# Twice as many early row gathers in a four-layer graph network, and six instead of seven gathers per unit in layer 0

### Which function is being tuned?

```python
def _L0_gnn_ref(nodes, edges, globals_, senders, receivers, We_kernel, We_bias, ...):
    sent = jnp.take(nodes, senders, axis=0)
    edge_feat = mish(sent + edges @ We_kernel + We_bias)
    aggr = jax.ops.segment_sum(edge_feat, receivers, num_segments=num_nodes)
    ...
def _L1_gnn_ref(x, edge_index, edge_attr, u, batch, W1, b1, W2, b2):
    row = edge_index[0]
    seg_sum = jax.ops.segment_sum(edge_attr, row, num_segments=N)
    seg_max = jax.ops.segment_max(edge_attr, row, num_segments=N)
    ...
edge_index = jnp.stack([src, dst])
x = _layernorm(x + _L0_gnn_ref(x, edge_attr_16, L0_gnn_globals_, src, dst, ...), axis=-1)
x = _layernorm(x + _L1_gnn_ref(x, edge_index, edge_attr_32, L1_gnn_u, batch0, ...), axis=-1)
...
```

### What was edited?

The early gathers become two tiles per unit, 202 in all, and each writes straight into its place in `early_x`. Their row numbers are taken from the resident `src_i`, whose load now goes first. GpSimd issues 8 of them while the keys load, 116 in the histogram, 6 while the starts are computed, and the remaining 72 at the head of the sort, ahead of its marks and sends. The ring of buffers, VectorE's copies of row numbers and ScalarE's copies out of the ring in the histogram are gone. In `edges01` GpSimd issues six gathers per unit, and ScalarE's copy moves two tiles in place of one.

```diff
+EARLY_LOAD, EARLY_HIST, EARLY_STARTS, EARLY_ALL = 8, 124, 130, 2 * UNITS
...
-        early_x = sb("early_x", [P, UNITS, D], F32, early_ctx)
+        early_x = sb("early_x", [P, UNITS, 2, D], F32, early_ctx)
+        early_got = early_ctx.enter_context(nc.semaphore("early_got"))
...
+        def early_gathers(pool, first, last):
+
+            for n in range(first, last):
+                unit, half = n // 2, n % 2
+                col = half * (TILES // 2) + unit * TPC
+                pool.indirect_dma_start(early_x[:, unit, half, :], None, a["x"],
+                                        bass.IndirectOffsetOnAxis(src_i[:, col:col + 1], 0)).then_inc(early_got, 16)
...
+                    sp.dma_start(src_i[:, :], a["src_rows"]).then_inc(rows_in, 16)
                     sp.dma_start(consts[:, :], a["consts"]).then_inc(loaded, 16)
...
-                    sp.dma_start(src_i[:, :], a["src_rows"]).then_inc(loaded, 16)
...
+                @block.gpsimd
+                def _(pool):
+                    pool.wait_ge(rows_in, 16)
+                    early_gathers(pool, 0, EARLY_LOAD)
...
-                        def index(un):
-                            wait(dve, got[un.s], un.landed_before(1))
-                            dve.tensor_copy(idx[:, un.s], src_i[:, bass.ds(un.n * TPC, 1)]).then_inc(idx_made, 1)
...
-                        pipeline(dve, [(index, 0), (hots, 1)], UNITS, RING)
+                        pipeline(dve, [(hots, 0)], UNITS, RING)
 
                     @block.gpsimd
                     def _(pool):
-                        def gather(un):
-                            wait(pool, idx_made, un.n + 1)
-                            wait(pool, moved, un.n + 1 - RING)
-                            hold(pool)
-                            pool.indirect_dma_start(early[:, un.s, :], None, a["x"],
-                                                    bass.IndirectOffsetOnAxis(idx[:, un.s, 0:1], 0)).then_inc(got[un.s], 16)
-                        pipeline(pool, [(gather, 0)], UNITS, RING)
+                        early_gathers(pool, EARLY_LOAD, EARLY_HIST)
...
-                        def move(un):
-                            wait(act, got[un.s], un.landed(1))
-                            act.copy(early_x[:, bass.ds(un.n, 1), :], early[:, un.s:un.s + 1, :]).then_inc(moved, 1)
-                        pipeline(act, [(distances, 0), (last_hots, 1), (move, 2)], UNITS, RING)
-                        act.wait_ge(moved, UNITS)
+                        pipeline(act, [(distances, 0), (last_hots, 1)], UNITS, RING)
...
+                    if k == 0:
+                        @block.gpsimd
+                        def _(pool):
+                            early_gathers(pool, EARLY_HIST, EARLY_STARTS)
...
                     @block.gpsimd
                     def _(pool):
+                        early_gathers(pool, EARLY_STARTS, EARLY_ALL)
                         pool.wait_ge(inited, 16)
...
+                        pool.wait_ge(early_got, 16 * EARLY_ALL)
...
-                            for q in range(TPC):
+                            for q in range(1, TPC):
                                 for h in range(2):
-                                    if (q, h) == (0, 0):
-                                        continue
                                     pool.indirect_dma_start(sent_x[:, un.s, q, h, :], None, a["x"],
...
-                            wait(pe, got[un.s], un.landed(2 * TPC - 1))
+                            wait(pe, got[un.s], un.landed(2 * (TPC - 1)))
...
-                            wait(act, got[un.s], un.landed_before(2 * TPC - 1))
+                            wait(act, got[un.s], un.landed_before(2 * (TPC - 1)))
...
-                            act.copy(sent_x[:, un.s, 0, 0:1, :], early_x[:, bass.ds(un.n, 1), :]).then_inc(early_moved, 1)
+                            act.copy(sent_x[:, un.s, 0:1], early_x[:, bass.ds(un.n, 1)]).then_inc(early_moved, 1)
```

More of the change, by code:

```diff
@@ L263, in program @@
         dst_sums = sort.enter_context(nc.psum_tensor("dst_sums", [P, 512], F32))[:, 0:BLOCKS]
+        def early_gathers(pool, first, last):
[4 more added lines that the diff above has]
+                                        bass.IndirectOffsetOnAxis(src_i[:, col:col + 1], 0)).then_inc(early_got, 16)
         def load_keys():
-            loaded, split, made = sem("k_loaded"), sem("k_split"), sem("k_made")
+            loaded, split, made, rows_in = sem("k_loaded"), sem("k_split"), sem("k_made"), sem("k_rows")
             with nc.Block() as block:
@@ L281, in _ @@
                     dve.memset(two_col[:, :], 2.0)
-                    dve.wait_ge(loaded, 112)
+                    dve.wait_ge(loaded, 96)
                     for k in range(2):
@@ L306, in source_histogram @@
                 deep = 2 * RING
-                idx = sb("h_idx", [P, RING, 1], I32, ctx)
-                early = sb("h_early", [P, RING, D], F32, ctx)
                 far = sb("h_far", [P, deep, P], BF16, ctx)
-                idx_made, moved, fars, lasts = sem("h_idxs"), sem("h_moved"), sem("h_fars"), sem("h_lasts")
-                got = [sem(f"h_got{s}") for s in range(RING)]
+                fars, lasts = sem("h_fars"), sem("h_lasts")
                 hot_lane = sb("h_lane", [P, deep, TPC, P], BF16, ctx)
```

### What does the profiler show before the change?

How to read it: one execution, slowest core, us unless ns; L and a number is a source line. 1 busy time by engine, 2 the same in 40 slices (tenths; PEclk the granted TensorE clock), 3 DMA queues, 4 the chain that set the end, 5 groups by cost and what they waited for, 6 DMA issues and landing times. The chain is left out here.

```text
span 5223.4 us, 84388 instructions
## 1 busy us (share of the span) xinstructions
PE 3318.1 (64%) x16460; PEld 2117.6 (41%) x16460; DVE 3800.9 (73%) x8727; ACT 1987.8 (38%) x4473; POOL 3646.9 (70%) x3613
## 2 busy tenths in 40 slices
PE   3355555554455555555588888888886566666666
PEld 2355455453233333332244544544444333333333
DVE  8566666665455555555499999999996677777775
ACT  8311111111444444433245455455552344443442
POOL 6677777776777777751377777777763777777774
PEclk9999999999755555555699999999995888888886
DMA  2233333332666666640266666666651555555552
GB/s 50 47 75 77 74 76 76 74 76 60 211 231 226 228 223 226 226 145 22 90 188 186 186 189 188 188 187 186 190 169 47 158 175 170 171 175 170 172 172 77
DMA packets 706799, 764.70 MB, mean 146 GB/s; under 512 B 259197, under 2 KB 538496, under 8 KB 706752
## 3 DMA queue, kind: packets, MB, share of 16 engines
q1 hardware_dynamic: 419424, 396.48, 25.9%
q0 software_dynamic: 121952, 207.85, 14.6%
q10 hardware_dynamic: 165376, 159.86, 8.8%
HBM read 474.29 MB, written 289.52 MB: 146 GB/s over the span
## 5 line engine op out<-in xcount | busy, mean ns | idle before, releaser
L1573 POOL DMA_INDIRECT e_kv<-kv_tab,e_idx x808 | 908.9, 1125 | 367.0 <-issue 195.6
L1768 POOL DMA_INDIRECT e_bg<-b_tab,e_idx x808 | 827.6, 1024 | 257.9 <-issue 226.2
L608 POOL DMA_INDIRECT rec_s<-r_rec,r_place_i x808 | 822.5, 1018 | 248.0 <-issue 226.0
L1338 POOL DMA_INDIRECT e_x<-in_x,e_idx x707 | 734.5, 1039 | 237.1 <-issue 203.9
L570 PE MATMUL r_got<-r_seen,r_hot_t 128*128 128x25 f32 x1616 | 379.5, 388 | 450.7 <-issue 322.9
L570 PEld LDWEIGHTS r_got<-r_seen,r_hot_t 128*128 128x128 f32 x1616 | 359.7, 328 | 466.8 <-issue 324.7
L512 DVE SCALAR_TENSOR_TENSOR r_junk<-r_row,key,consts 128x128 bf16<-128x128 int32 x808 | 237.9, 350 | 346.4 <-DMA r_row<-in_src_flat 346.4
L1851 DVE SCALAR_TENSOR_TENSOR e_bg<-e_wd,weight_s,e_bg 128x128 f32<-128x128 f32 x808 | 230.6, 347 | 264.7 <-DMA e_bg<-b_tab,e_idx 264.7
L589 ACT CAST r_hot_t<-r_flip 128x512 f32<-128x512 bf16 x202 | 118.2, 585 | 719.5 <-PE r_flip L555 719.5
L1494 DVE TENSOR_SCALAR e_cap<-e_y 128x512 f32<-128x512 f32 x101 | 48.1, 476 | 459.7 <-ACT e_y L1462 450.4
L1808 PE MATMUL e_z<-e_h,e_w 128*128 128x512 f32 x404 | 270.0, 756 | 155.3 <-ACT e_h L1828 155.3
(11 more groups left out here) (309 smaller groups left out, 8954.7 us busy)
## 6 DMA issues: line engine op xcount, KB each, us to landing
run<-e_rows ACTq DMA_DIRECT2D x404, 256.0 KB
run<-e_rows ACTq DMA_DIRECT2D x202, 260.0 KB
r_row<-in_src_flat SPq DMA_DIRECT2D x202, 256.0 KB
q_rows<-e_zero SPq DMA_DIRECT2D x101, 512.0 KB
a_rows<-e_zero SPq DMA_DIRECT2D x101, 512.0 KB
e_qg<-q_rows SPq DMA_DIRECT2D x202, 256.0 KB
e_ag<-a_rows SPq DMA_DIRECT2D x202, 256.0 KB, 3.9
e_keep<-keep_d SPq DMA_DIRECT2D x303, 128.0 KB
```

The costliest lines, as they stand in the source:

```text
L608: pool.indirect_dma_start(rec_s, bass.IndirectOffsetOnAxis(place_i[:, ch.s, t:t + 1], 0), rec[:, ch.s, t, :], None).then_inc(sent[ch.s], 16)
L1338: pool.indirect_dma_start(sent_x[:, un.s, q, h, :], None, a["x"], bass.IndirectOffsetOnAxis(idx[:, un.s, h, q:q + 1], 0)).then_inc(got[un. ...
L1573: pool.indirect_dma_start(kv_g[:, ch.s, t, :], None, kv_tab, bass.IndirectOffsetOnAxis(idx[:, ch.s, t:t + 1], 0)).then_inc(got[ch.s], 16)
L1768: pool.indirect_dma_start(b_g[:, ch.s, t, :], None, b_tab, bass.IndirectOffsetOnAxis(idx[:, ch.s, t:t + 1], 0)).then_inc(got[ch.s], 16)
```

### How long did it take before?

| | before |
|---|---|
| time, median of 3 runs | 5219.81 us (5214.14 to 5225.63) |
| the profiled execution, its own time | 5225.21 us |
| its span | 5223.4 us |
| POOL (GpSimd) busy | 3646.9 us, 70% |
| DVE (VectorE) busy | 3800.9 us, 73% |
| PE (TensorE) busy | 3318.1 us, 64% |
| ACT (ScalarE) busy | 1987.8 us, 38% |

### What was expected?

The prediction took GpSimd to bound the sort and SyncE's DMA queue to set the end of edges01. Its terms were 5220 + 98 - 30 = 5288 us; it predicted 5285 us, range 5190 to 5318 us.

### Faster or slower?

Slower: a run takes 1.6% more time than it did.

| | before | after |
|---|---|---|
| time, median | 5218.39 us (4 runs, 5214.14 to 5225.63) | 5304.99 us (4 runs, 5298.51 to 5312.71) |
| the profiled execution, its span | 5223.4 us | 5296.7 us |
| first mark of the sort | 181.9 us | 276.3 us |
| `edges01` starts (SyncE's first load) | 1304.5 us | 1400.3 us |
| `edges01` ends (first gather of `nodes01`) | 2301.6 us | 2389.6 us |

The ratio is 1.0165, with a 95% interval of 1.0147 to 1.0183: the change costs 87 us. The stages that follow hold no edit. That they are 15 us shorter here goes mostly with the two executions that were profiled: that of before took 7 us more than its median, that of after 6 us less.

A forecast was written before the change was run, and what follows sets the result against it.

The forecast's parts named there:

- The cost ahead of the sort: Ahead of the sort's marks: 202 gathers at about 1.33 us shift the whole sort by about 98 us.
- VectorE's and ScalarE's copies leaving the histogram: In the histogram: removing these copies brings nothing, as they are covered by GpSimd, which now bounds it.
- the queue of DMAs that SyncE issues: In edges01: the DMA queue behind SyncE, with its two clearing stores, already sets the end of the stage.
- Three signs: In edges01: SyncE's last loads after GpSimd's last gather, 9.85 us per unit against 9.4, ScalarE waiting 42 times for keep rows.
- 30 us back: In edges01: of 135 us of GpSimd gathers removed, only about 30 us come off the end of the stage.
- 0.3 us per unit: In edges01: less contention in SyncE's queue and faster first units save perhaps 0.3 us per unit over 101 units.
- the two clearing stores of 512 KB: In edges01: these stores are part of the DMA queue behind SyncE that sets the end of the stage.
- The way to the other side: In edges01: SyncE only followed the gathers, all 135 us come back, kernel about 5183 us; chance of faster 0.24.

### Why was the prediction right?

**The main cause of the 87 us.** The change puts 72 gathers ahead of the sort, a stage that GpSimd bounds throughout (its 808 sends with all idle time are 1070 of 1123 us), so all of it shifts: the first mark moves from 181.9 to 276.3 us, by 94.4 us. In exchange it removes 101 gathers from `edges01`, which GpSimd does not bound, and that stage gives back 8 us (997.1 to 989.4 us). With those 72 gathers left out the kernel took 1.0002 of before (0.9988 to 1.0015); with the 101 gathers put back into `edges01` that stage took 997.7 us. 94.4 less 7.7, and 1 us more in the sort, makes 88 us; the medians differ by 87 us.

**The cost ahead of the sort.** The prediction expected a shift of 98 us from 202 gathers at 1.33 us; it was 94.4 us, as a gather cost 0.97 us plus 0.3 us of issue. It also expected that VectorE's and ScalarE's copies leaving the histogram would bring nothing. That held: VectorE computed the rows of the marks, at the end of the stages ahead of the sort, at 178.0 us after and 174.7 us before, 3 us later under 116 gathers in place of 101.

**What edges01 gives back.** The prediction read that stage as bound by the queue of DMAs that SyncE issues, although GpSimd looked full. Three signs carried that: SyncE issued the last unit's loads 9 us after GpSimd's last gather had ended, it needed 9.85 us a unit against 9.4, and ScalarE waited for rows that SyncE had loaded. All three stood after the change too: SyncE's last loads came 14 us after the last gather had ended, its pace was 9.71 us a unit with 14% fewer gathers in it, and ScalarE waited for a keep row in 79 of about 81 units.

The three signs tell of the end of the stage and not of the whole of it. These rows of before are the first gathers of units 17 and 100 and the last gather of all, then TensorE's waits between 1450 and 1600 us and ScalarE's between 2100 and 2255 us:

```profile
1463.63 1.02 POOL L1338 DMA_INDIRECT e_x<-in_x,e_idx  x1 [0.30 <-issue]
...
2247.74 0.95 POOL L1338 DMA_INDIRECT e_x<-in_x,e_idx  x1 [0.30 <-issue]
...
2255.51 0.95 POOL L1338 DMA_INDIRECT e_x<-in_x,e_idx  x1 [0.31 <-issue]
...
PE e_z L1393 <- DMA e_x<-in_x,e_idx: 28.3, 10, 3.5
...
ACT e_side L1453 <- DMA e_keep<-keep_s: 45.1, 15, 3.1
```

At unit 17 SyncE was 16 us ahead of the gathers (1447.13 us), and TensorE waited for gathered tiles; at unit 100 it was 17 us behind them (2264.74 us), and ScalarE waited for SyncE's rows. So GpSimd did hold back the first part of the stage, but SyncE lost 0.4 us a unit all the while and ended last. Fewer gathers only brought forward the point from which SyncE is behind: after the change it was 7 us behind at unit 17 already.

The size was off: the prediction expected 30 us back, from less contention and faster first units, and 8 us came. The reason that it gave for these 30 us, 0.3 us per unit, was a guess that no row carried. From unit 17 on a unit took 0.14 us less, 12 us in all, and the first 17 units took 3 us more (146.1 as against 142.7 us). The terms of the prediction add up to 5288 us, 17 us less than was measured: 22 us too much given back, less 4 us too much charged to the shift, and less some 2 us of smaller terms.

**Where the pacing comes from.** The prediction named the two clearing stores of 512 KB as what fills that queue. This is half of it. Taking the stores of one table out of `edges01` and into the sort did shorten the stage to 865.3 us, but splitting two small loads with all stores in place did more: the attributes, 64 KB, and the keep row of layer 0, 128 KB, have an outermost dimension of 2. Split into halves, same bytes, same queue, `edges01` fell from 989.4 to 842.5 us. While an issue of SyncE was held for 3.1 us the 16 engines were about a tenth busy at some 50 GB/s, which fits two engines at work (2 of 16 is 0.125), and with the split the rate in the stage rose from 224 to 268 GB/s. The Trainium skill, DMA: Bandwidth & Descriptors, section Rules for kernel authors, says that an outermost dimension of fewer than 16 confines a whole DMA to at most that many engines; the trace agrees, by that low share and by the split. The traces name no single engine, so that both loads run on the same two is inferred, not seen. Another issuing engine did not help: with the keep row issued by ScalarE the stage took 996.3 us and ScalarE's issues were held for up to 3.3 us. The Trainium skill, Trainium Kernel Development and Optimization, section Key Constraints, states that the DMAs issued by SyncE, ScalarE and GpSimd all run on the same 16 DMA engines; this run agrees with it.

**The way to the other side.** The prediction named as its strongest rival that SyncE merely followed the gathers, so that all 135 us come back and the kernel takes 5183 us; its range began at 5190 us and so left this time out. This did not hold for the kernel as it stood. Once the two loads are split it nearly holds: the 101 gathers are then worth 121 us (963.3 to 842.5 us). The changed kernel then takes 5180 us. That this is so near to 5183 us is luck, as the split makes the kernel before 12 us faster too, and the change gains 30 us on top of that and not 37.

### What carries over to other kernels?

Moving work off an engine pays only in a stage which that engine ends. When two engines both look full, compare who comes last at the end of the stage and the pace per unit of each: here the DMA issues ran at 9.85 us a unit and GpSimd at 9.4, so taking gathers away could give back little. An engine that others wait for in the first part of a stage need not be the one that ends it. A DMA issue that takes 3 us where its twin takes 0.4, with the DMA engines nearly idle meanwhile, can point at a load that runs on few of them; here splitting the loads with an outermost dimension of 2 took the hold away.

### What was not expected of the hardware?

- Two loads of 192 KB together, of about 1.9 MB of SyncE's and ScalarE's transfers per unit, held the stage of the changed kernel at 224 GB/s and 9.7 us a unit; split in two each, the same bytes went at 268 GB/s.
- The sends of the sort took 1.02 us each while 75 GB/s were moved in all, but the sort lost 106 us when the 404 zero stores of 256 KB ran beside it (DMA busy share 0.55 in place of 0.31): each send took 1.06 us, 30 us in all, and the waits for the places grew from 18.5 to 85.7 us. VectorE, which computes the places, waited 538 us for its rows of keys where it had waited 430 us; whether this delay is what makes the places late was not tried.
